# Attention output as eight matmuls a step behind the up blocks, an earlier tanh, and two banks for the down sums

## What was changed

- **Attention output.** V's high and low halves lie side by side (33 columns each, in rows of 68). For each head, one matmul of 66 columns multiplies the high half of the probabilities by both halves of V, and one of 33 columns the low half of the probabilities by V's high half. The eight matmuls of a step no longer stand behind the up block: one pair stands behind each three matmuls of it.
- **VectorE** adds the two parts of 33 columns (a new `tensor_reduce`), before the reciprocal and the product that were there.
- **Tanh.** In one step of four ScalarE does the tanh of the gate block ahead of the four exponentials.
- **GpSimd** takes the low half of the probabilities before the low half of the feed-forward's inner value, and no longer after it.
- **Down sums.** They go to two banks in turn; VectorE takes a sum out one step later (steps of remainder 3 and no longer 2), and its store to HBM follows one step later.

```diff
@@ tiles and banks
-        vpart = [[carve16(136)[:, 0:NK * KD].rearrange("p (g d) -> p g d", d=KD) for _ in range(2)]
-                 for _ in range(2)]
+        vboth = [carve16(NK * 68).rearrange("p (g d) -> p g d", d=68) for _ in range(2)]
+        vpart = [(both[:, :, 0:KD], both[:, :, KD:2 * KD]) for both in vboth]
-        o_ps = bk_qo[:, 352:352 + NR * 36].rearrange("p (h d) -> p h d", d=36)
+        o_ps = bk_qo[:, 0:NR * 68].rearrange("p (h d) -> p h d", d=68)
+        accs = (bk_acc, bk_pt)
+        osum = bk_qo[:, 288:288 + NR * 34].rearrange("p (h d) -> p h d", d=34)[:, :, 0:KD]
@@ TensorE, up(b, c)
+                for k in range(KT):
+                    if ffn_live(b, c) and not final(b, c):
+                        last = three(bk_up[:], rows[:, k, :], rows[:, KT + k, :], up_t[:, 0, k, cols],
+                                     up_t[:, 1, k, cols], k == 0, k == KT - 1)
+                        if k == KT - 1:
                             last.then_inc(u_ready, 1)
+                    if unit(4):
+                        if k == 0:
+                            if (kc - 4) % 4 == 0:
+                                ge(pe, v_ready, b + kc - 4 + 4)
+                            ge(pe, pt_in[(kc - 4) % 2], turned(b, kc - 4))
+                            ge(pe, ao_ready, b + kc - 4)
+                        u, tile = (kc - 4) % 4, pt[(kc - 4) % 2]
+                        both = vboth[((kc - 4) // 4) % 2]
+                        pe.matmul(o_ps[:, k, 0:2 * KD], tile[:, k, :], both[:, u, 0:2 * KD],
+                                  start=k == 0, stop=False, skip_group_check=True)
+                        last = pe.matmul(o_ps[:, k, 0:KD], tile[:, NR + k, :], both[:, u, 0:KD],
+                                         start=False, stop=k == NR - 1, skip_group_check=True)
+                        if k == NR - 1:
+                            last.then_inc(o_ready, 1)
@@ TensorE, others(b, c)
-                if unit(4):
...
-                    for n in range(NR):
-                        last = three(o_ps[:, n, 0:KD], tile[:, n, :], tile[:, NR + n, :],
-                                     vh[:, u, :], vl[:, u, :], True, True)
-                    last.then_inc(o_ready, 1)
...
+                    acc = accs[((c - 2) // 4) % 2]
                     if j == 0:
-                        ge(pe, yout_ready, b + c - 2)
+                        ge(pe, yout_ready, b + c - 2 - 4)
...
-                        last = three(bk_acc[:], tile[:, hi, :], tile[:, lo, :], down_t[:, 0, KT * j + n, :],
+                        last = three(acc[:], tile[:, hi, :], tile[:, lo, :], down_t[:, 0, KT * j + n, :],
@@ ScalarE, first(b, c)
+                if kc % 4 == 3:
+                    gate_tanh()
+                    exponentials()
+                else:
+                    exponentials()
+                    gate_tanh()
@@ GpSimd, step(b, c)
-                if ffn_live(b, c - 1) and not final(b, c - 1):
-                    ge(pool, hhi_ready, b + c)
-                    nc.gpsimd.tensor_tensor(hdp[:, 1, :], hd, hdp[:, 0, :], ALU.subtract).then_inc(hlo_ready, 1)
-
                 if unit(2):
                     ge(pool, ph_ready, b + kc - 1)
                     nc.gpsimd.tensor_tensor(pp[:, 1, :], sm[kc % 2].rearrange("p h t -> p (h t)"), pp[:, 0, :],
                                             ALU.subtract).then_inc(pl_ready, 1)
+
+                if ffn_live(b, c - 1) and not final(b, c - 1):
+                    ge(pool, hhi_ready, b + c)
+                    nc.gpsimd.tensor_tensor(hdp[:, 1, :], hd, hdp[:, 0, :], ALU.subtract).then_inc(hlo_ready, 1)
@@ VectorE, rest(b, c)
-                if (c - 6) % 4 == 0 and ffn_live(b, c - 6):
-                    m = ((c - 6) // 4) % 2
+                if (c - 7) % 4 == 0 and ffn_live(b, c - 7):
+                    m = ((c - 7) // 4) % 2
...
-                    v.scalar_tensor_tensor(yout[m], bk_acc[:], FO, x1f[m], ALU.mult, ALU.add
+                    v.scalar_tensor_tensor(yout[m], accs[m][:], FO, x1f[m], ALU.mult, ALU.add
                                            ).then_inc(yout_ready, 4)
...
                 if unit(4):
+                    u = (kc - 4) % 4
                     ge(v, o_ready, b + kc - 3)
                     ge(v, ao_ready, b + kc - 4)
-                    v.reciprocal(rsum.unsqueeze(2), o_ps[:, :, HD:KD]).then_inc(rsum_ready, 1)
...
+                    v.tensor_reduce(osum, o_ps[:, :, 0:2 * KD].rearrange("p h (w d) -> p h d w", w=2), AX, ALU.add
+                                    ).then_inc(osum_ready, 1)
+                    ge(v, osum_ready, b + kc - 3)
+                    v.reciprocal(rsum.unsqueeze(2), osum[:, :, HD:KD]).then_inc(rsum_ready, 1)
...
-                                    o_ps[:, :, 0:HD], rsum.unsqueeze(2).broadcast_to([P, NR, HD]), ALU.mult
+                                    osum[:, :, 0:HD], rsum.unsqueeze(2).broadcast_to([P, NR, HD]), ALU.mult
                                     ).then_inc(ao_ready, 1)
```

More of the change, by code:

```diff
@@ L62, in bass_xattn_ffn @@
     STEPS = B * NK
-    assert T == P and IT == 2 * GROUP and NK == 4 and CK == P and C == 512 and STEPS % GROUP == 0
+    assert T == P and IT == 2 * GROUP and NK == 4 and NR == KT and CK == P and C == 512 and STEPS % GROUP == 0
     KD = HD + 1
@@ L266, in bass_xattn_ffn @@
         o_ready = sem("o_ready")
+        osum_ready = sem("osum_ready")
         rsum_ready = sem("rsum_ready")
@@ L316, in bass_xattn_ffn @@
         last_up = (bk_up, bk_s)
-        last_abs = (bk_ht, bk_pt)
+        last_abs = (bk_ht, bk_row)
         def final(b, c):
@@ L502, in step @@
                     sp.dma_start(x1_rows[bass.ds(at, P), :], x1[par]).then_inc(x1_out[par], 16)
[L504 to L507, removed]
+                if c % 4 == 0 and ffn_live(b, c - 8):
+                    m = ((c - 8) // 4) % 2
+                    at = sp.snap(b * 32 + (c - 8) * 32) if live else (b + c - 8) * 32
+                    ge(sp, yout_ready, b + c - 8 + 4)
                     sp.dma_start(out_rows[bass.ds(at, P), :], yout[m]).then_inc(y_out[m], 16)
@@ L626, in up, with unit @@
             def up(b, c):
+                live = not isinstance(b, int)
+                kc = c + LEAD
+                def unit(lag):
+                    return live or 0 <= b + kc - lag < STEPS
                 if ffn_live(b, c):
@@ L630, in up @@
                     ge(pe, hst, 2 * b + 2 * c)
[L631 to L636, removed]
-                            last.then_inc(u_ready, 1)
-                    else:
+                for k in range(KT):
[3 more added lines that the diff above has]
+                        if k == KT - 1:
+                            last.then_inc(u_ready, 1)
+                    if unit(4):
[12 more added lines that the diff above has]
+                            last.then_inc(o_ready, 1)
@@ L639, in up @@
+                if final(b, c):
+                    for half in range(2):
+                        cols = slice(j * 512 + half * HALF, j * 512 + (half + 1) * HALF)
                         for k in range(KT):
-                            last = three(bk_up[:], rows[:, k, :], rows[:, KT + k, :], up_t[:, 0, k, cols],
-                                         up_t[:, 1, k, cols], k == 0, k == KT - 1)
+                            last = three(last_up[half][:, 0:HALF], rows[:, k, :], rows[:, KT + k, :],
+                                         up_t[:, 0, k, cols], up_t[:, 1, k, cols], k == 0, k == KT - 1)
@@ L790, in first, with exponentials, gate_tanh @@
                     nc.scalar.activation(aop[:, 0, :], ao[((kc - 8) // 4) % 2], ACT.Copy).then_inc(aoh_ready, 4)
[L792 to L802, removed]
+                def exponentials():
+                    if unit(2):
+                        ge(act, nmax_ready, b + kc - 1)
+                        for n in range(NR):
+                            last = nc.scalar.activation(sm[kc % 2][:, n, :], sm[kc % 2][:, n, :], ACT.Exp,
+                                                        bias=nmax[kc % 2][:, n:n + 1])
+                        last.then_inc(p_ready, 1)
+                def gate_tanh():
+                    if ffn_live(b, c):
+                        ge(act, g_ready, b + c + 1)
+                        ge(act, h_ready, b + c)
+                        nc.scalar.activation(th, bk_gate[:], ACT.Tanh, scale=FTH).then_inc(th_ready, 1)
+                if kc % 4 == 3:
[4 more added lines that the diff above has]
+                    gate_tanh()
                 if unit(2):
@@ L1148, in rest @@
                                     ).then_inc(aol_ready, 4)
-                if (c - 6) % 4 == 0 and ffn_live(b, c - 6):
-                    m = ((c - 6) // 4) % 2
-                    ge(v, x1f_in[m], dma_count(b, c - 6))
-                    ge(v, d_done, b + c - 6 + 4)
-                    ge(v, y_out[m], dma_count(b, c - 6) - 16)
-                    v.scalar_tensor_tensor(yout[m], bk_acc[:], FO, x1f[m], ALU.mult, ALU.add
```

(19 more changed lines are left out.)

## What the kernel has to compute

```python
x = x + attention(layernorm(x), ctx, ctx, ...)       # (32, 128, 512), ctx (32, 128, 128)
x = x + ffn(layernorm(x), gate_w, up_w, down_w)      # inner size 2048

# attention, for each of 4 key heads g and the 4 query heads n on it
scores = einsum('bgnqd,bgkd->bgnqk', qg, k) * scale  # causal mask
attn = softmax(scores)
out = einsum('bgnqk,bgkd->bgnqd', attn, v)
out = out.reshape(B, T, C) @ w_out.T

# ffn: dq rounds each block of 32 to fp8 with the block's own scale
gate = dq(x) @ dq(gate_w).T
up = dq(x) @ dq(up_w).T
h = silu(gate) * up
out = dq(h) @ dq(down_w).T
```

## Baseline

| | before |
| --- | --- |
| time, median of 3 runs | 1344.09 us (1343.82 to 1344.2) |
| profiled execution: time, span | 1342.86 us, 1341.1 us |
| TensorE (PE) busy | 1221.9 us, 91% |
| VectorE (DVE) busy | 1110.1 us, 83% |
| GpSimd (POOL) busy | 1042.6 us, 78% |
| ScalarE (ACT) busy | 757.0 us, 56% |
| PE busy from 340 to 1240 us | 900.00 of 900.00 us, granted clock 1.00 |
| PE in 40 slices of the span, tenths | 0455559999999999999999999999999999999998 |
| DVE in 40 slices of the span, tenths | 7889878888888888888888888888888888876554 |
| PE's share of the chain that ended last | 82% |

### Its profile

How to read it: one execution, slowest core, us unless ns; L and a number is a source line. 1 busy time by engine, 2 the same in 40 slices (tenths; PEclk the granted TensorE clock), 3 DMA queues, 4 the chain that set the end, 5 groups by cost and what they waited for, 6 DMA issues and landing times.

```text
span 1341.1 us, 26080 instructions
## 1 busy us (share of the span) xinstructions
PE 1221.9 (91%) x7308; PEld 602.7 (45%) x7308; DVE 1110.1 (83%) x2206; ACT 757.0 (56%) x1587; POOL 1042.6 (78%) x972
## 2 busy tenths in 40 slices
PE   0455559999999999999999999999999999999998
PEld 0233334444444444444444444444444444444443
DVE  7889878888888888888888888888888888876554
ACT  1577865556656556555555655665655655553222
POOL 3888997888888887888888878888888888865553
PEclk9975769999999999999999999999999999999999
DMA  9845754666666655656565565566665666654222
GB/s 315 315 113 132 178 94 97 130 127 131 135 139 131 132 127 120 136 128 131 131 136 128 126 129 125 128 135 139 131 133 128 121 137 131 125 121 95 63 63 56
DMA packets 467318, 177.40 MB, mean 132 GB/s; under 512 B 431936, under 2 KB 436416, under 8 KB 466240
## 3 DMA queue, kind: packets, MB, share of 16 engines
q1 hardware_dynamic: 467264, 176.77, 59.0%
HBM read 55.05 MB, written 16.78 MB: 54 GB/s over the span
## 4 chain that ended last, share of the span: by engine, by line
PE 82%; DVE 1%; POOL 1%; issue 0%; ACT 0%; DMA 0%; DVEq 0%; POOLq 0%; SPq 0%; ACTq 0%
PE bk_acc L710 8%; PE bk_gate L710 8%; PE bk_gate L712 8%; PE bk_acc L712 8%; PE bk_acc L711 8%; PE bk_gate L711 8%; PE bk_up L712 8%; PE bk_up L711 8%; PE bk_up L710 8%; PE bk_s L672 2%; PE bk_row L710 2%; PE bk_row L712 2%; PE bk_row L711 2%; PE bk_qo L712 1%; PE bk_qo L711 1%; PE bk_qo L710 1%
## 5 line engine op out<-in xcount | busy, mean ns | idle before, releaser
L785 ACT ACTIVATE bk_ht<-area 128x512 f32<-128x512 f32 x127 | 76.4, 602 | 286.5 <-POOL area L996 286.5
L978 POOL TENSOR_TENSOR area<-area 128x512 f16<-128x512 f32 x127 | 147.0, 1157 | 99.4 <-ACT area L831 99.4
L973 POOL TENSOR_TENSOR area<-area 128x512 f32<-128x512 f32 x127 | 134.5, 1059 | 106.3 <-DVE area L1171 106.0
L710 PE MATMUL bk_acc<-down_t,area 128*128 128x512 f16 x512 | 194.2, 379 | 2.1 <-DMA area<-area 2.1
L710 PE MATMUL bk_gate<-gate_t,area 128*128 128x512 f16 x512 | 194.9, 381 | 1.4 <-DVE area L1189 0.8
L711 PE MATMUL bk_gate<-gate_t,area 128*128 128x512 f16 x512 | 194.7, 380 | 0.0
L712 PE MATMUL bk_gate<-gate_t,area 128*128 128x512 f16 x512 | 194.7, 380 | 0.0
L711 PE MATMUL bk_acc<-down_t,area 128*128 128x512 f16 x512 | 194.2, 379 | 0.0
L712 PE MATMUL bk_acc<-down_t,area 128*128 128x512 f16 x512 | 194.2, 379 | 0.0
L712 PE MATMUL bk_up<-up_t,area 128*128 128x512 f16 x512 | 193.8, 378 | 0.0
L710 PE MATMUL bk_up<-up_t,area 128*128 128x512 f16 x512 | 193.8, 378 | 0.0
(11 more groups left out here) (212 smaller groups left out, 2771.4 us busy)
## 6 DMA issues: line engine op xcount, KB each, us to landing
area<-in_x_dram SPq DMA_DIRECT2D x64, 256.0 KB, 2.8
area<-area SPq DMA_TRANSPOSE x577, 3.1
x_scratch<-area SPq DMA_DIRECT2D x32, 256.0 KB, 2.2
area<-x_scratch SPq DMA_DIRECT2D x32, 256.0 KB, 2.9
out_dram<-area SPq DMA_DIRECT2D x32, 256.0 KB, 2.2
gate_t<-in_L_ffn_gate_w_dram SPq DMA_DIRECT2D x4, 1024.0 KB, 9.5
up_t<-in_L_ffn_up_w_dram SPq DMA_DIRECT2D x1, 4096.0 KB, 19.2
down_t<-in_L_ffn_down_w_dram SPq DMA_DIRECT2D x1, 4096.0 KB, 21.1
```

Of the source, the lines that this page charges most:

```text
L710: pe.matmul(dst, lhs_hi, rhs_hi, start=start, stop=False)
L973: nc.gpsimd.tensor_tensor(blocks(hd), blocks(yq[(c - 1) % 2]), spread(hm[(c - 1) % 2], NB), ALU.mult).then_inc(hd_ready, 1)
L978: nc.gpsimd.tensor_tensor(hdp[:, 1, :], hd, hdp[:, 0, :], ALU.subtract).then_inc(hlo_ready, 1)
```

## Measured

The kernel now needs 0.71% more time.

The changed kernel takes 1353.15 us (median of 6 executions, 1351.79 to 1356.47) against 1343.76 us for the kernel before beside it: a ratio of 1.0071, with a 95% interval of 1.0061 to 1.0082. The forecast was 1335.7 us, 1331 to 1343.

The account below looks back on a forecast made before the run. The prediction took TensorE to bound the kernel from 340 to 1240 us. From 1344.1 us it took 10.4 for cheaper attention matmuls and added 2 for the set-up: 1335.7 us, range 1331 to 1343.

Parts of the forecast that it names:

- the saving on TensorE: Attention-output matmuls: four pairs take about 0.21 us instead of 0.30, so 0.09 us less in each of 116 steps, 10.4 us.
- the sum's own price: VectorE's new sum reads 264 elements and was put at 0.40 us a step with its wait.
- the set-up: Opening stretch, TensorE half idle and VectorE 80% busy: twelve sums of 0.40 us cost up to 5 us, taken as 2.
- The slack falls to about zero: VectorE's product before the gate block: its 1.1 us of slack is used up in one step of four; TensorE stays nearly full.
- 1.1 us of slack: Between the end of VectorE's product (line 1189) at 705.12 and the gate block's start at 706.22, in one step.
- The forecast's own terms: Gate slack 1.1 us: sums, output line and later up block take 1.7; tanh returns 0.59, GpSimd 0.3, earlier gate 0.09.
- what GpSimd's new order is worth: GpSimd's new order probably gives back 0.3 us before line 1107.
- The other side: VectorE misses the gate by 0.5 us in 29 tiles (14.5 us), set-up pays 3: 1351 us; slower by over 0.2%, chance 0.11.

## Afterwards

### Why the prediction was wrong

**The main cause.** The new sum on VectorE turned a small gain into a loss. The changed kernel took 1353.15 us, 0.71% above the kernel before; the same kernel with only the sum taken out (V's low half is then missing from its result) took 1340.95 us, 0.25% below it. The kernel before with the eight matmuls alone took 1342.22 us without the sum and 1350.37 us with it. The sum stands in the chain that feeds TensorE's next blocks: in the steps whose number divides by 4, the down block's transposed input landed 0.89 us before the block started in the median of the kernel before, and 0.05 us in every one of 22 in the changed kernel. The sum doesn't do this alone there. With the sum kept and only VectorE's output instruction put back one step earlier, the kernel took 1345.15 us, so the later output instruction costs about 9 us beside the sum.

**Nearly right: the saving on TensorE.** The forecast was 28 and 25 ns for the two matmuls of a pair, 0.21 us for eight and 0.09 us less in a step. Measured: 0.058 us a pair, 0.23 us for four, and 0.08 us less in a step (8.21 us from 8.29). Over the forecast's 116 steps that is 9.3 us and not 10.4. The Trainium skill, page "TensorE: Matmul & The Clock Gate", section "Back-to-back issue gap", gives about 60 cycles or 25 ns for 1 to 64 columns and N / 2.4 + 2.5 ns above that, as the gap of an isolated matmul. The trace agrees: the matmul of 66 columns is 0.03 us ahead of the next, and the matmuls of 33 columns stood 25 ns apart in the kernel before (in a pair the one of 33 columns is 29 ns ahead of the next). For a stream of weight loads and matmuls the same section gives about 131 ns at 512 columns and 81 ns at 128; here 216 and 54 ns were measured in such a stream, and that decides.

**Nearly right: the sum's own price, and the set-up.** The sum was put at 0.40 us with its wait. It takes 0.43 us, and 0.46 us to the next instruction. In the set-up it was to cost 2 us: of the 3.5 us by which step 1 starts late, 0.9 arose before it ran, and without the sum step 1 starts 0.4 us early. That leaves 2.6 to 3.0 us in this execution.

**Wrong: "The slack falls to about zero, but in one step of four only; I expect TensorE still full, or nearly."** This is the step that failed. The slack before the gate block did fall, from 0.72 to 0.19 us in the median of the steps whose number divides by 4, and only 2.4 us of gaps stand there. But TensorE did not stay full: from 330 to 1120 us it stopped for 13.7 us, 10.7 of them before down blocks. The step failed in three ways.

- *Only one of TensorE's inputs was looked at.* The forecast checked the gate block and never the down block, whose input leaves the same stretch of VectorE and then takes GpSimd, ScalarE, GpSimd and a DMA. Its lead in the kernel before was 0.89 us in the median, hardly more than the gate's 0.72. The output instruction was counted against the gate, but it also stands ahead of that input: with it put back where it was, the gaps before down blocks fell from 10.7 to 3.8 us.
- *One step was read, not the tightest.* The forecast took 1.1 us of slack between VectorE's product and the gate block from one step, whose number leaves 1 when divided by 4. The output instruction loads the steps whose number divides by 4. Over steps 24 to 93 of the kernel before, the product ended 1.02 us ahead of the gate block in the median of the former and 0.72 us in that of the latter, there at the least 0.12 us. TensorE was busy 900 of 900 us in that kernel, and yet the other engines were 0.1 us from stopping it. The forecast's own terms leave more than zero (1.1 - 1.7 + 0.59 + 0.3 + 0.09 = 0.38 us); with 0.72 us in the place of 1.1 they leave nothing.
- *Shorter steps of TensorE were counted in full.* Without the sum, the eight matmuls alone gave 1342.22 us and with the rest of the change 1340.95 us, against 1344.81 us for the kernel before beside them: 2.6 to 3.9 us, where 10.4 had been forecast. VectorE, GpSimd and ScalarE hand values round in a ring; that a shorter TensorE step helps only down to their own pace, about 35.6 us for four steps against 35.43 for TensorE alone, is my reading and not shown by a run of its own.

**Not seen: what GpSimd's new order is worth.** The forecast gave it probably 0.3 us before the scores. With the old order put back GpSimd waited 0.77 us a step for ScalarE, and the changed kernel took 1358.97 us, 5 us longer: the gaps before gate blocks grew from 2.4 to 11.8 us, while those before down blocks fell from 10.7 to about 5.3 us.

**The other side.** The forecast's way to a slower kernel was VectorE missing the gate by 0.5 us in each of 29 groups of four steps, with 3 us for the set-up, and 1351 us. The kernel took 1353.15 us, and the gap was of that size (four steps took 36.00 us where TensorE alone needs 35.43, so 0.57 us), mostly before the down block and not the gate. That its number came near is in part luck, as the wait it names is not the one that cost most. The chance of 0.11 for it was too low for a sum whose slack had been worked down to zero.

**Where the time went,** in the profiled execution, 13.6 us later than before at the last block: 3.5 us until step 1, 5.4 from there to step 22, 4.2 from step 22 to 94, 0.5 after that. The 5.4 us are the waits while the steps settle after the set-up, with the single wait of 2.2 us for one transpose among them. Without the sum the same four stretches gave -0.4, +0.9, -2.7 and -0.7 us.

### What to carry to other kernels

A bounding engine that is 100% busy says nothing of how far the others are from stopping it. Before moving work off it onto another engine, take for each value it waits for the lead over many rounds, in the steps where the new work lands, look at the smallest lead and not at a typical one, and follow every chain that leaves the stretch where the work is added, the DMAs included. Spare time of an engine counts only if it lies ahead of the value in question: here VectorE idled 1.2 us once in four steps for TensorE's up block, and 0.46 us added a few instructions later still stopped TensorE.

### What was not expected of the hardware

The interleaving itself cost next to nothing: a pair of matmuls of 66 and 33 columns, each with its own weights, took 0.058 us between two of 512 columns, which kept their distance of 0.216 us. And one transposing DMA can be late without any delay in its issue: the input of one down block took 1.26 us to issue, as usual, and landed 4.91 us after it where 3.35 us is the median of 127 (three others took 4.7 us or more, and one in the kernel before 4.95). The down block, without slack, waited 2.2 us. The transpose behind it took 2.25 us to issue. Such issues are not rare: against a median of 1.23 us, seven of 577 took over 1.8 us in this execution, and six in that of the kernel before.
